# Two first-layer chunks of an interaction network as three rounded matmuls each, with the low parts on GpSimd

**Profiler page.** The page is one execution under the profiler, slowest core; times in us unless marked ns, Lnnn a source line. Parts: engine busy times, 40 slices in busy tenths (PEclk is TensorE's granted clock), DMA queues, the critical chain, the costliest instruction groups (busy, mean ns, idle before and its releaser), DMA issues.

```text
span 1761.3 us, 27261 instructions
## 1 busy us (share of the span) xinstructions
PE 1690.2 (96%) x6808; PEld 1278.6 (73%) x6808; DVE 1551.7 (88%) x5159; ACT 1270.4 (72%) x4315; POOL 1393.8 (79%) x1044
## 2 busy tenths in 40 slices
PE   0699999999999999999999999999999999999998
PEld 0376777777777777777777777777777777777773
DVE  0688999999999999999999999999999999999981
ACT  1477777777777777777777777777777777777772
POOL 7399988888888888888888888888888867766770
PEclk9999999999999999999999999999999999999999
DMA  4422221221222222122122212212221221222000
GB/s 112 160 64 64 82 62 61 81 78 46 81 81 62 61 81 80 44 81 81 60 63 81 78 46 81 81 58 65 82 78 45 81 79 54 64 79 75 2 1 1
DMA packets 84369, 119.47 MB, mean 68 GB/s; under 512 B 13201, under 2 KB 34321, under 8 KB 84082
## 3 DMA queue, kind: packets, MB, share of 16 engines
q1 hardware_dynamic: 75586, 112.73, 19.9%
q0 software_dynamic: 8192, 4.21, 1.7%
q10 hardware_dynamic: 432, 0.79, 0.1%
HBM read 109.29 MB, written 8.39 MB: 67 GB/s over the span
## 4 chain that ended last, share of the span: by engine, by line
PE 88%; POOL 8%; issue 2%; DVE 1%; DMA 1%; ACT 0%; ACTq 0%; POOLq 0%; SPq 0%; DVEq 0%
PE ps L516 25%; PE ps L515 25%; PE ps L514 25%; PE ps L504 12%; POOL emb L223 3%; POOL scaled L230 2%; POOL scaled L233 1%; PE ps L508 1%; PE ps L578 1%; POOL fold L238 1%; DVE acc L440 1%; PE ps L572 0%; PE ps L573 0%; DMA x_rep<-x_by_field 0%; ACT scaled L303 0%
## 5 line engine op out<-in xcount | busy, mean ns | idle before, releaser
L303 ACT ACTIVATE scaled<-ps,emb 128x128 f32<-128x128 f32 x4096 | 1171.0, 372 | 393.4 <-PE ps L516 388.1
L440 DVE SCALAR_TENSOR_TENSOR acc<-ps,emb,acc 128x128 f32<-128x128 f32 x3328 | 964.0, 343 | 57.1 <-PE ps L516 42.8
L514 PE MATMUL ps<-w_lo,p_hi 128*128 128x512 f32 x2048 | 904.4, 442 | 7.0 <-DVE acc L440 3.5
L516 PE MATMUL ps<-w_hi,p_lo 128*128 128x512 f32 x2048 | 804.7, 393 | 0.0
L515 PE MATMUL ps<-w_hi,p_hi 128*128 128x512 f32 x2048 | 803.0, 392 | 0.0
L230 POOL TENSOR_TENSOR scaled<-scaled 128x1024 f32<-128x1024 f32 x256 | 614.0, 2399 | 234.0 <-ACT scaled L303 232.8
L514 PEld LDWEIGHTS ps<-w_lo,p_hi 128*128 128x128 f32 x2048 | 385.7, 188 | 152.3 <-issue 61.8
L515 PEld LDWEIGHTS ps<-w_hi,p_hi 128*128 128x128 f32 x2048 | 385.1, 188 | 134.3 <-issue 59.7
L516 PEld LDWEIGHTS ps<-w_hi,p_lo 128*128 128x128 f32 x2048 | 384.6, 188 | 83.5
L233 POOL TENSOR_TENSOR scaled<-scaled 128x512 f32<-128x512 f32 x256 | 333.2, 1302 | 20.1
L504 PE MATMUL ps<-z,w_in 128*128 128x512 f32 x512 | 263.0, 597 | 58.3 <-DVE z L401 58.3
(11 more groups left out here) (42 smaller groups left out, 284.4 us busy)
## 6 DMA issues: line engine op xcount, KB each, us to landing
x_rep<-x_by_field SPq DMA_DIRECT2D x381, 256.0 KB, 3.8
x_by_field<-x_t SPq DMA_DIRECT2D x128, 64.0 KB
emb<-table,ids_sb POOLq DMA_INDIRECT x256, 2.4
scaled<-filt SPq DMA_DIRECT2D x1, 2048.0 KB, 12.1
t_w<-w_top SPq DMA_DIRECT2D x2, 512.0 KB
x_rep<-x_by_field ACTq DMA_DIRECT2D x3, 256.0 KB, 4.8
w_in<-filt SPq DMA_DIRECT2D x1, 384.0 KB, 3.5
w_in<-filt_t SPq DMA_DIRECT2D x1, 384.0 KB, 3.7
```

The source lines that it names most:

```text
L303: one = nc.scalar.activation(scaled[:, g % 3, H_BANK * c + j, :], ps[:, A_AT + n % A_RING, j * N2:(j + 1) * N2], ACT.Copy, scale=field_sca ...
L440: nc.vector.scalar_tensor_tensor(to, ps[:, D_AT + n % D_RING, j * N2:(j + 1) * N2], field_scalar(g, H_BANK * (A_BANKS + c) + j), before, A ...
L514: nc.tensor.matmul(to, p_hi[:, t % 2, cols], w1_lo[:, c, :], start=True, stop=False)
L516: return nc.tensor.matmul(to, p_lo[:, t % 2, cols], w1_hi[:, c, :], start=False, stop=True)
```

**Timings so far.**

- time, median of 3 runs: 1762.48 us (1761.47 to 1762.66)
- the profiled execution's own time, its span: 1763.09 us, 1761.3 us
- granted clock of TensorE, mean: 0.998
- busy: TensorE matmuls: 1690.2 us, 96%
- busy: VectorE: 1551.7 us, 88%
- busy: GpSimd: 1393.8 us, 79%
- busy: ScalarE: 1270.4 us, 72%
- GpSimd per slot, means: fold of 1024, 512 and 256 columns, one gather: 2399, 1302, 738 and 969 ns

**Reference program.**

```python
e = jnp.stack([tbl_0[ids[:, 0]], ..., tbl_31[ids[:, 31]]], axis=1)     # 1024 x 32 x 32
x0 = prev = e
outs = []
for W in (filter_0, filter_1):            # (1, 32*32, 128) and (1, 32*128, 128)
    z = jnp.einsum('bhd,bmd->bhmd', x0, prev)
    b, h, m, d = z.shape
    cur = jax.nn.relu(jnp.einsum('bpd,pn->bnd', z.reshape(b, h * m, d), W[0]))
    prev = cur
    outs.append(cur)
z = jnp.sum(jnp.concatenate(outs, axis=1), axis=-1)
h = jnp.concatenate([z, dense_ctx], axis=1)
h = jnp.maximum(h @ W_top1 + b_top1, 0.0)
h = jnp.maximum(h @ W_top2 + b_top2, 0.0)
y = h @ W_top3
```

**Modification.** From tile 2 on, chunks 0 and 1 of the first layer no longer go as one full float32 matmul each. The product `z1` is rounded by ScalarE (`z1_hi`), GpSimd subtracts to give the rest (`z1_lo`), the weights are split once at the start (`w0_hi`, `w0_lo`), and TensorE runs three rounded matmuls per chunk. The chunks go in the order 2, 3, 0, 1; chunks 2 and 3 stay in full float32. VectorE makes `z1` chunks 2 and 3 and the half chunk two steps earlier than before. GpSimd does the two subtractions of a tile behind the folds of the tile's third and fourth slots, ahead of the gather there.

```diff
--- before.py
+++ after.py
@@ -37,6 +37,9 @@
 HALF = FIELDS // 2
 GROUPS = P // 32
 TURNS = 4
+SPLIT = 2
+LOW_POOL = 2
+SPLIT_FROM = 2
 Z1_OPS = SHIFTS + 1
 
 TOP1 = 512
@@ -49,10 +52,13 @@
 
 
 STEPS = D_TILE * A_BANKS
-L1_AT = {10: 0, 12: 1, 14: 2}
-L1_END = {0: 3, 2: 4}
+L1_AT = {10: 2, 12: 3, 14: 0}
+L1_END = {0: 1, 2: 4}
+L1_ORDER = (2, 3, 0, 1)
 P_AT, SUM1_AT = 4, 5
-Z1_AT = {0: 0, 2: 1, 8: 2, 10: 3, 12: 4}
+Z1_AT = {0: 0, 2: 1, 6: 2, 8: 3, 10: 4}
+HI_AT = {5: 0, 7: 1}
+LOW_AFTER = {2: 0, 3: 1}
 HALF_AT, R_AT, RELU_AT = 14, 15, 3
 TURN_AT = 7
 SUM2_AT = 8
@@ -77,6 +83,10 @@
         eye = sb("eye", [P, P], F32)
         x_rep = sb("x_rep", [P, 2, SHIFTS + 2, COLS], F32)
         z1 = sb("z1", [P, SHIFTS + 1, COLS], F32)
+        z1_hi = sb("z1_hi", [P, SPLIT, COLS], F32R)
+        z1_lo = sb("z1_lo", [P, SPLIT, COLS], F32R)
+        w0_hi = sb("w0_hi", [P, SPLIT, N1], F32R)
+        w0_lo = sb("w0_lo", [P, SPLIT, N1], F32R)
         half_hl = sb("half_hl", [P, COLS], F32R)
         w0_in = sb("w0_in", [P, 2, SHIFTS + 2, N1], F32)
         mask = sb("mask", [P, 1], F32)
@@ -129,6 +139,8 @@
         rep_in = [sem("rep_in_even"), sem("rep_in_odd")]
         z1_ready = sem("z1_ready")
         r_ready = sem("r_ready")
+        z1_hi_ready = sem("z1_hi_ready")
+        z1_lo_pool = sem("z1_lo_pool")
         half_hi = sem("half_hi")
         half_lo = sem("half_lo")
         w0_ready = sem("w0_ready")
@@ -238,6 +250,11 @@
                 nc.gpsimd.tensor_tensor(fold[:, s, :, :], scaled[:, s, 0:2, :], scaled[:, s, 2:4, :],
                                         ALU.add).then_inc(folded, 1)
 
+            def z1_low(t, n):
+                pool.wait_ge(z1_hi_ready, SPLIT * (t - SPLIT_FROM) + n + 1)
+                nc.gpsimd.tensor_tensor(z1_lo[:, n, :], z1[:, n, :], z1_hi[:, n, :].bitcast(F32),
+                                        ALU.subtract).then_inc(z1_lo_pool, 1)
+
             def fold_sum1(k):
                 wide = sum1_wide[:, k % 2, :]
                 pool.wait_ge(sum1_done, T_BLOCK * (k + 1))
@@ -252,6 +269,8 @@
                 gather(0, f)
             for g in range(SLOTS):
                 fold_products(g)
+                if g % D_TILE in LOW_AFTER and g // D_TILE + 2 < TILES:
+                    z1_low(g // D_TILE + 2, LOW_AFTER[g % D_TILE])
 
                 if g < BLOCK_SLOTS // 2:
                     for f in (2 * g, 2 * g + 1):
@@ -272,6 +291,7 @@
             nc.scalar.activation(w1_hi[:].rearrange("p c n -> p (c n)"), w1_raw, ACT.Copy).then_inc(w1_hi_ready, 1)
             act.wait_ge(w0_ready, 1)
             nc.scalar.activation(w0_lhh[:], w0_in[:, 0, SHIFTS, :], ACT.Copy).then_inc(w0_hi_ready, 1)
+            nc.scalar.activation(w0_hi[:], w0_in[:, 0, 0:SPLIT, :], ACT.Copy).then_inc(w0_hi_ready, 1)
             act.wait_ge(ctx_loaded, 16 * 6)
             nc.scalar.activation(ctx_hhl[:], ctx_in[:], ACT.Copy).then_inc(ctx_hi, 1)
             nc.scalar.activation(wc_lhh[:], wc_in[:], ACT.Copy).then_inc(ctx_hi, 1)
@@ -281,6 +301,12 @@
                 if t >= 1:
                     act.wait_ge(z1_ready, Z1_OPS * t)
                 nc.scalar.activation(ps[:, R_BANK, :], x_rep[:, t % 2, 0, :], ACT.Copy).then_inc(r_ready, 1)
+
+            def z1_high(t, n):
+                act.wait_ge(z1_ready, Z1_OPS * t + n + 1)
+                if t > SPLIT_FROM:
+                    act.wait_ge(l1_chunks, SHIFTS * (t - 1) + L1_ORDER.index(n) + 1)
+                nc.scalar.activation(z1_hi[:, n, :], z1[:, n, :], ACT.Copy).then_inc(z1_hi_ready, 1)
 
             def half_high(t):
                 act.wait_ge(z1_ready, Z1_OPS * (t + 1))
@@ -332,6 +358,8 @@
                         relu1(t + 1)
                     if step == SUM2_AT and t % T_BLOCK == 0 and t:
                         take_sum2(block_of(t) - 1)
+                    if step in HI_AT and t + 2 < TILES:
+                        z1_high(t + 2, HI_AT[step])
                     if step == HALF_AT and t + 2 < TILES:
                         half_high(t + 2)
                     if step == R_AT and t + 3 < TILES:
@@ -361,7 +389,9 @@
             dve.wait_ge(w0_loaded, 48)
             w0_sum = w0_in[:, 0, :, :]
             nc.vector.tensor_tensor(w0_sum, w0_sum, w0_in[:, 1, :, :], ALU.add).then_inc(w0_ready, 1)
-            dve.wait_ge(w0_hi_ready, 1)
+            dve.wait_ge(w0_hi_ready, 2)
+            nc.vector.tensor_tensor(w0_lo[:], w0_sum[:, 0:SPLIT, :], w0_hi[:].bitcast(F32),
+                                    ALU.subtract).then_inc(w0_lo_ready, 1)
 
             nc.vector.scalar_tensor_tensor(w0_lhh[0:64, :], w0_lhh[0:64, :].bitcast(F32), mask[0:64, :],
                                            w0_sum[0:64, SHIFTS + 1, :], ALU.mult, ALU.add).then_inc(w0_lo_ready, 1)
@@ -394,8 +424,10 @@
 
                 dve.wait_ge(r_ready, t + 1)
                 dve.wait_ge(rep_in[t % 2], 16 * REPS * (t // 2 + 1))
-                if t >= 1 and n < SHIFTS:
-                    dve.wait_ge(l1_chunks, SHIFTS * (t - 1) + n + 1)
+                if t > SPLIT_FROM and n < LOW_POOL:
+                    dve.wait_ge(z1_lo_pool, LOW_POOL * (t - SPLIT_FROM - 1) + n + 1)
+                elif t >= 1 and n < SHIFTS:
+                    dve.wait_ge(l1_chunks, SHIFTS * (t - 1) + L1_ORDER.index(n) + 1)
                 elif t >= 1:
                     dve.wait_ge(l1_done, t)
                 nc.vector.tensor_tensor(z1[:, n, :].rearrange("p (d g r) -> p g d r", d=D_TILE, g=GROUPS),
@@ -493,16 +525,24 @@
         @block.tensor
         def _(pe):
             def l1(t, n):
-                if n == 0:
+                if n == L1_ORDER[0]:
                     pe.wait_ge(w0_ready, 1)
                     if t >= 1:
                         pe.wait_ge(sum1_done, t)
                     if t >= T_BLOCK + 2:
                         pe.wait_ge(s2_taken, block_of(t - 2))
-                if n < SHIFTS:
+                first = n == L1_ORDER[0]
+                if n < SPLIT and t >= SPLIT_FROM:
+                    pe.wait_ge(z1_hi_ready, SPLIT * (t - SPLIT_FROM) + n + 1)
+                    nc.tensor.matmul(ps[:, L1_BANK, :], w0_lo[:, n, :], z1_hi[:, n, :], start=first, stop=False)
+                    nc.tensor.matmul(ps[:, L1_BANK, :], w0_hi[:, n, :], z1_hi[:, n, :], start=False, stop=False)
+                    pe.wait_ge(z1_lo_pool, LOW_POOL * (t - SPLIT_FROM) + n + 1)
+                    nc.tensor.matmul(ps[:, L1_BANK, :], w0_hi[:, n, :], z1_lo[:, n, :],
+                                     start=False, stop=False).then_inc(l1_chunks, 1)
+                elif n < SHIFTS:
                     pe.wait_ge(z1_ready, Z1_OPS * t + n + 1)
                     nc.tensor.matmul(ps[:, L1_BANK, :], w0_in[:, 0, n, :], z1[:, n, :],
-                                     start=(n == 0), stop=False).then_inc(l1_chunks, 1)
+                                     start=first, stop=False).then_inc(l1_chunks, 1)
                 else:
                     pe.wait_ge(half_lo, t + 1)
                     nc.tensor.matmul(ps[:, L1_BANK, :], w0_lhh[:], half_hl[:], start=False, stop=True).then_inc(l1_done, 1)
@@ -535,8 +575,8 @@
                 pe.wait_ge(sum1_done, min(T_BLOCK * (k + 1) + 2, TILES))
                 nc.tensor.transpose(s2_ps, sum2_rows[:, k % 2, :], eye[:]).then_inc(s2_turned, 1)
 
-            pe.wait_ge(w0_lo_ready, 1)
-            for n in range(Z1_OPS):
+            pe.wait_ge(w0_lo_ready, 2)
+            for n in (*L1_ORDER, SHIFTS):
                 l1(0, n)
             pe.wait_ge(w1_lo_ready, 1)
             for g in range(A_LEAD):
```

**Outcome.** Change in run time: +1.0%.

The changed kernel takes 1780.28 us (median of 4 runs, 1780.25 to 1781.12) against 1762.56 us for the kernel before on the same chip: slower, ratio 1.0103 with a 95% interval of 1.0086 to 1.0121, some 18 us. The profiled execution's span is 1778.5 us.

The account below looks back on a forecast made before the run. TensorE was taken to pace the middle, with GpSimd nearly as full and already the limit in the first 16 slots. Sum: 1762.5 + 11 (opening) + 0 (middle) - 4 (last slots) = 1769 us, 8 in 10 between 1755 and 1782.

Parts of the forecast that it names:

- TensorE saves 0.18 us per split chunk: First layer, middle of the run: three rounded matmuls take 0.69 us against 0.87; 22 us in all if nothing else moves.
- the last 48 slots: End of the run, no gathers: GpSimd has room and some ten tiles give back 0.36 us each, 4 us.
- In the first 16 slots, with two gathers each: Opening: GpSimd is already the limit, so eight low parts of 1.33 us lie on the path, 11 us lost.
- In the 192 slots with one gather each: Slots 16 to 207: GpSimd's work per tile reaches about 25.6 us, the old pace; gain eaten, 0 us within 3.
- ScalarE's roundings and VectorE's earlier products find room: Every split tile: ScalarE's two extra roundings and VectorE's earlier products fit in; no time in the sum.
- The rival: Low parts fit GpSimd's waits, TensorE keeps the pace: most of 22 us back, some 1745 us; faster given 0.18.
- The unevenness of GpSimd: GpSimd's two heavy slots side by side in a tile: would add some us instead; not in the sum.

**Why the kernel became slower, and where the prediction was right and wrong.**

The main cause, shown, is a collision: GpSimd no longer waits, so VectorE's subtraction for the half chunk, an instruction that the change does not touch, falls into GpSimd's longest fold, and both engines lose time. With one operand of that subtraction read from PSUM (zeros in place of the rounded half, so that difference is left out) and with all low parts in place, the kernel took 1762.4 us, as much as the kernel before: the collision is worth 17.9 us.

What brings it about is the work that the change moves to GpSimd, 160.8 us, where GpSimd had only 2.7 us of waiting per tile. GpSimd becomes the engine that sets the pace: it held 8% of the chain that ended last before and 67% after. With the low parts made for one tile only, and all other engines doing the same work, the kernel took 1748.5 us: 14 us faster than before instead of 18 us slower.

The prediction said 1769 us (1755 to 1782) and slower; 1780.3 us was measured. The time lies inside the range, close to its upper end, and the direction came out, but both by luck: the sum forecast a loss of 6.5 us without the collision, and without it the kernel took 1762.4 us, neither slower nor faster. The 18 us came from a term that the sum did not have. Point by point:

- TensorE saves 0.18 us per split chunk. Right: three rounded matmuls hold it for 0.70 us where a full float32 chunk holds it for 0.87 us. The saving shows in full only where no other engine sets the pace: a gain of 4.2 us over the last 48 slots, where GpSimd issues no gathers. The prediction had 4 us.
- In the first 16 slots, with two gathers each, GpSimd already sets the pace, so eight low parts of 1.33 us cost 11 us. Right: the changed kernel is 9.8 us behind at slot 15, and with the split started four tiles later, so that no low part falls into these slots, the kernel took 1770.4 us, 9.9 us less.
- In the 192 slots with one gather each, GpSimd's work with two more low parts per tile comes out at the old pace, so the gain is eaten and nothing is lost, 0 us within 3. This is the step that failed: the stretch lost 12.0 us. The sum of GpSimd's own instructions was sized well: with the collision taken away a tile took 25.57 us, against about 25.6 us forecast. As the old pace was 25.71 us, the stretch then even gained 4.7 us. The sum left out that GpSimd's instructions do not keep their length when they fall beside others.
- The missing term is the collision. VectorE's subtraction for the half chunk reads two operands from SBUF. Before, it met a gather or a gap of GpSimd in 57 of 60 tiles and took 0.69 us. Once GpSimd no longer waits, it falls into the fold of 1024 columns in 48 of 60 tiles, is held until that fold ends (median 1.83 us), and GpSimd's next fold takes 1.64 us instead of 1.30. With one operand read from PSUM it still fell into that fold in 48 tiles, yet both were back at 0.69 and 1.30 us, a tile of the middle stretch fell from 25.91 to 25.57 us, and the whole kernel from 1780.3 to 1762.4 us (16.9 of these 17.9 us were saved by the start of the last slot's merge). Without the collision the opening's loss and the gains of the other stretches balance.
- The Trainium skill, "SBUF — State Buffer", section "Who interferes with whom", states this rule: a VectorE instruction with two SBUF inputs contends with a GpSimd instruction that reads SBUF, and one with at most one SBUF input, outside VectorE's two-port modes, does not. By that rule the trace agrees on both halves: the wait of over 1 us beside a fold in 48 of 48 cases, and 691 to 693 ns in all 64 with the second operand in PSUM. The same page of the Trainium skill, in its section "Summary: rules for kernel authors", says that the second one to issue fully blocks until the first finishes. On VectorE's side the trace of the changed kernel agrees: the subtraction ended 0.55 to 0.56 us after the fold each time. On GpSimd's side the next fold began 0.08 us after the one before, beside the subtraction, and lost 0.34 us, less than the 0.48 us for which the subtraction still ran.
- ScalarE's roundings and VectorE's earlier products find room. Right as far as the kernel with the low parts made for one tile shows it: with both still in place it took 1748.5 us, less than the one before.
- The rival, that the low parts fit into GpSimd's waits and the kernel ends near 1745 us, did not come: GpSimd's waits for the scaled products fell from 104.9 to 2.7 us per 1000 us, so the low parts used them up and the pace was no longer TensorE's.
- The unevenness of GpSimd, two heavy slots side by side, that the prediction named as a possible extra, is not what added the time: with the low parts in the same two slots and only the collision taken away the kernel was back at 1762.4 us.

**What to carry to other kernels.**

Before moving work to an engine with a fifth of its span idle, take its wait per tile, stage by stage, and lay the new work against it: here 2.7 us of wait met 2.7 us of work, and the opening had hardly any wait (0.2 us from 100 to 190 us). An engine that stops waiting also shifts against its neighbours; look for instructions of VectorE with two SBUF operands that used to fall into GpSimd's waits. Reading one operand from PSUM took the collision away here, with zeros as that operand; a kernel that puts the true operand there, or moves the instruction, was not run. A full float32 matmul turned into three rounded ones saved a fifth of its time, and that is worth having only if the split's extra elementwise work has a free engine.

**What the runs showed of the hardware.**

A GpSimd fold of 1024 columns held a VectorE subtraction of 64x512 with two SBUF operands: begun inside the fold, it ended 0.55 to 0.56 us after it in 48 of 48 cases, 1.51 to 2.90 us long instead of 0.69, and the fold behind lost 0.34 us. With one operand in PSUM the same subtraction inside the same fold took 0.69 us in 48 of 48.

The issuing of a gather (0.96 us) did not hold it: in the kernel before, 40 that began 0.18 to 0.21 us before the end of one, with GpSimd waiting behind it, took 0.69 us. In the changed kernel, four that began 0.09 to 0.14 us before the end of a gather with a fold right behind took 3.09 to 3.11 us. How it goes with one that begins early in a gather, no run shows.
